# A recurrent layer without GpSimd: the through term on DVE and the output bias on PE

### Which function is being tuned?

```python
residual = x                                   # (1, 4096, 256), already normed
uv = x @ in_proj_w + in_proj_b
u, v = (uv[..., :D], uv[..., D:])
v = jax.nn.silu(v)
v_local = _dwconv(v, conv_w, conv_b)           # depthwise, 3 taps
a = jax.nn.sigmoid(logit_a)
def step(h, vt):
    h = a * h + ssm_b * vt
    return (h, ssm_c * h + ssm_d * vt)
_, y_seq = lax.scan(step, h0, v_local)         # along the 4096 positions
out = u * jax.nn.silu(y_seq)
out = out @ out_proj_w + out_proj_b
h = out + residual
return layernorm(h) * ln_w + ln_b
```

### What was edited?

The scan's input is scaled by b*c (a column `through`, computed once) instead of b, so that the scan yields c*h. DVE's joining operation becomes v*d + c*h, reading v from vT in place, and the buffer dv with GpSimd's multiplication goes. The output bias is added by a matmul of one row (a row of ones by the bias row) ahead of each of the four output tiles of a chunk, in the same accumulation, and GpSimd's addition of the bias goes.

```diff
--- before.py
+++ after.py
@@ -403,7 +403,9 @@
             decays = sb("decays", [P, KD, CH], stack=s2)
             t1 = sb("t1", [P, 2, KD, CH], stack=s2)
             hs = sb("hs", [P, 2, KD, CH], stack=s2)
-            bv, dv = ([W["hT"][:, 4 * par + 2 * m:4 * par + 2 * m + 2, :] for par in range(2)] for m in range(2))
+            through = sb("through", [P, KD], stack=s2)
+            one = sb("one", [1, P], stack=s2)
+            bv = [W["hT"][:, 4 * par:4 * par + 2, :] for par in range(2)]
             oT = t1
             rn = nbuf
             col = lambda j, k: c0[:, j, k:k + 1]
@@ -440,9 +442,10 @@
                         act.wait_ge(sem("conv_done"), n + 2)
                         act.sem_inc(sem("conv_known"), 1)
                         for k in range(KD):
-                            i = nc.scalar.activation(bv[par][:, k, :], vT[:, k, ds(n * CH, CH)], ACT.Copy, scale=col(SB, k))
+                            i = nc.scalar.activation(bv[par][:, k, :], vT[:, k, ds(n * CH, CH)], ACT.Copy, scale=through[:, k:k + 1])
                         i.then_inc(sem("bv_ready"), 1)
 
+                    act.wait_ge(sem("scan_consts"), 1)
                     turned(0, 0)
                     chunk(0, 0)
                     chunk(1, 1)
@@ -478,6 +481,7 @@
                 @block.tensor
                 def _(pe):
                     pe.wait_ge(sem("later_loaded"), 32)
+                    pe.wait_ge(sem("scan_consts"), 1)
 
                     def turn(n, par):
                         pe.wait_ge(sem("normed"), nbase + n + 1)
@@ -499,10 +503,11 @@
                         pe.wait_ge(sem("gated"), n + 1)
                         pe.wait_ge(sem("h_saved"), n)
                         for t in range(TPC):
+                            to = ps[:, 6 - 2 * par + t // 2, (t % 2) * D:(t % 2 + 1) * D]
+                            nc.tensor.matmul(to, one[:, :], ob[0:1, :], start=True, stop=False)
                             for k in range(KD):
-                                i = nc.tensor.matmul(ps[:, 6 - 2 * par + t // 2, (t % 2) * D:(t % 2 + 1) * D],
-                                                     oT[:, par, k, t * P:(t + 1) * P], wo[:, k, :],
-                                                     start=(k == 0), stop=(k == KD - 1))
+                                i = nc.tensor.matmul(to, oT[:, par, k, t * P:(t + 1) * P], wo[:, k, :],
+                                                     start=False, stop=(k == KD - 1))
                         i.then_inc(sem("wo_done"), 1)
 
                     turn(0, 0)
@@ -513,28 +518,6 @@
                         output(2 * i, 0)
                         output(2 * i + 1, 1)
 
-                @block.gpsimd
-                def _(pool):
-                    def terms(n, par):
-                        pool.wait_ge(sem("y_done"), n)
-                        pool.wait_ge(sem("conv_done"), n + 2)
-                        pool.sem_inc(sem("conv_seen"), 1)
-                        for k in range(KD):
-                            i = nc.gpsimd.tensor_tensor(dv[par][:, k, :], vT[:, k, ds(n * CH, CH)], col(SD, k).to_broadcast([P, CH]), ALU.mult)
-                        i.then_inc(sem("dv_ready"), 1)
-
-                    def residual(n, par):
-                        pool.wait_ge(sem("rn_ready"), n + 1)
-                        nc.gpsimd.tensor_tensor(rn[:, par, :, :], rn[:, par, :, :], ob[:, None, :].to_broadcast([P, TPC, D]),
-                                                ALU.add).then_inc(sem("rnb_ready"), 1)
-
-                    with pool.Fori(0, NCH // 2) as i:
-                        terms(2 * i, 0)
-                        terms(2 * i + 1, 1)
-                    with pool.Fori(0, NCH // 2) as i:
-                        residual(2 * i, 0)
-                        residual(2 * i + 1, 1)
-
                 @block.vector
                 def _(dve):
                     s = Steps(dve, sem("scan_start"))
@@ -542,7 +525,10 @@
                     s.add(nc.vector.memset(vT[:, :, 0:1], 0.0))
                     s.add(nc.vector.memset(vT[:, :, T + 1:T + 2], 0.0))
                     s.add(nc.vector.memset(decays[:, :, :], 1.0))
+                    s.add(nc.vector.memset(one[:, :], 1.0))
+                    s.add(nc.vector.tensor_tensor(through[:, :], c0[:, SB, :], c0[:, SC, :], ALU.mult))
                     s.wait()
+                    dve.sem_inc(sem("scan_consts"), 1)
                     dve.sem_inc(sem("conv_done"), 1)
                     dve.sem_inc(sem("y_done"), 1)
                     dve.sem_inc(sem("h_saved"), 1)
@@ -577,9 +563,8 @@
                             steps.add(nc.vector.tensor_tensor_scan(hs[:, par, k, :], decays[:, k, :], bv[par][:, k, :],
                                                                    hs[:, 1 - par, k, CH - 1:CH], ALU.mult, ALU.add))
                         steps.wait()
-                        dve.wait_ge(sem("dv_ready"), n + 1)
                         for k in range(KD):
-                            i = nc.vector.scalar_tensor_tensor(vT[:, k, ds(n * CH, CH)], hs[:, par, k, :], col(SC, k), dv[par][:, k, :],
+                            i = nc.vector.scalar_tensor_tensor(vT[:, k, ds(n * CH, CH)], vT[:, k, ds(n * CH, CH)], col(SD, k), hs[:, par, k, :],
                                                                ALU.mult, ALU.add)
                         i.then_inc(sem("y_done"), 1)
 
@@ -616,7 +601,7 @@
                         gsteps.at = n * (1 + STATS)
                         dve.wait_ge(sem("wo_done"), n)
                         gate(n + 1, 1 - par)
-                        dve.wait_ge(sem("rnb_ready"), n + 1)
+                        dve.wait_ge(sem("rn_ready"), n + 1)
                         dve.wait_ge(sem("wo_done"), n + 1)
                         gsteps.add(nc.vector.tensor_tensor(Hb[:, ds(n * TPC, TPC), :], rn[:, par, :, :],
                                                            ps[:, 6 - 2 * par:8 - 2 * par, :].rearrange("p b (t d) -> p (b t) d", d=D), ALU.add))
```

### What does the profiler show before the change?

One profiled execution on the slowest core, in us unless ns is written; L12 is line 12 of the kernel. 1 busy time (PEld: TensorE's weight loads), 2 busy tenths in 40 slices (PEclk: granted clock), 3 DMA queues, 4 the chain that ended last, 5 costly groups with the idle time before them and its releaser, 6 DMA issues. The chain is left out here.

```text
span 4257.6 us, 76504 instructions
## 1 busy us (share of the span) xinstructions
PE 3917.1 (92%) x25948; PEld 1544.1 (36%) x25948; DVE 3355.8 (79%) x5748; ACT 2494.4 (59%) x4666; POOL 349.6 (8%) x401
## 2 busy tenths in 40 slices
PE   8985798878869999999999999999999999998878
PEld 5643465546412222222222222222222222224546
DVE  3248553327989999999999999999999999973416
ACT  1243112202315888888888888888888888885202
POOL 0013310000550000000000000000000000000001
PEclk9997899878958999999999999999999999999879
DMA  3000003350321101101001011011011011002271
GB/s 95 0 0 0 0 0 118 149 208 22 118 52 23 28 9 27 25 11 27 19 17 27 10 26 27 5 31 27 5 30 28 5 27 31 5 9 85 112 282 40
DMA packets 85534, 187.62 MB, mean 44 GB/s; under 512 B 20472, under 2 KB 45592, under 8 KB 82248
## 3 DMA queue, kind: packets, MB, share of 16 engines
q1 hardware_dynamic: 85320, 184.35, 14.3%
HBM read 162.39 MB, written 17.04 MB: 42 GB/s over the span
## 5 line engine op out<-in xcount | busy, mean ns | idle before, releaser
L1733 DVE TENSOR_REDUCE mp<-ps 128x1 f32<-128x512 f32 x4096 | 2539.8, 683 | 48.6 <-PE ps L1619 31.9
L1538 ACT ACTIVATE pb<-ps 128x512 f32<-128x512 f32 x4096 | 2113.1, 604 | 547.8 <-PE ps L1684 547.6
L1619 PE MATMUL ps<-k_high,q_high 64*128 64x512 bf16 x4096 | 1438.3, 388 | 46.1 <-DMA k_high<-qk_parts 35.0
L1684 PE MATMUL ps<-q_high,k_high 64*128 64x512 bf16 x4096 | 1312.5, 379 | 0.0
L1679 PE MATMUL ps<-q_rest,k_rest 35*128 35x512 bf16 x4096 | 1225.4, 380 | 0.0
L1639 PE MATMUL ps<-pb,vst 128*32 128x512 f32 x8200 | 1092.4, 605 | 0.7 <-ACT pb L1538 0.7
L1679 PEld LDWEIGHTS ps<-q_rest,k_rest 35*128 35x128 bf16 x4096 | 305.2, 93 | 990.2 <-ACT pb L1538 839.0
L1619 PEld LDWEIGHTS ps<-k_high,q_high 64*128 64x128 bf16 x4096 | 383.6, 94 | 647.8 <-DVE mp L1733 494.6
L1684 PEld LDWEIGHTS ps<-q_high,k_high 64*128 64x128 bf16 x4096 | 383.1, 95 | 100.0 <-issue 0.3
L243 ACT ACTIVATE hT<-ps,b 128x512 f32<-128x512 f32 x128 | 87.9, 687 | 312.0 <-PE ps L267 312.0
L1639 PEld LDWEIGHTS ps<-pb,vst 128*32 128x32 f32 x8200 | 161.4, 108 | 236.3 <-ACT pb L1538 197.6
(11 more groups left out here) (307 smaller groups left out, 2668.7 us busy)
## 6 DMA issues: line engine op xcount, KB each, us to landing
ring<-in_e_W SPq DMA_DIRECT2D x16, 2048.0 KB, 18.2
ring_again<-in_e_W SPq DMA_DIRECT2D x16, 2048.0 KB, 19.2
ring<-in_e_Wg SPq DMA_DIRECT2D x8, 2048.0 KB, 22.9
k_high<-qk_parts SPq DMA_DIRECT2D x64, 256.0 KB, 4.2
ring_again<-in_e_Wg SPq DMA_DIRECT2D x8, 2048.0 KB, 22.6
qk_parts<-part SPq DMA_DIRECT2D x32, 384.0 KB, 2.6
k_rest<-qk_parts SPq DMA_DIRECT2D x64, 128.0 KB, 6.0
invb<-inverse_sums SPq DMA_DIRECT2D x32, 256.0 KB
```

What stands on the lines that cost most here:

```text
L1538: nc.scalar.activation(pb[:, (4 * kt + j) % PRING, :], ps[:, SC + j, :], ACT.Exp).then_inc(sem("exp_done"), 1)
L1619: nc.tensor.matmul(ps[:, bank(slot), :], q_high[rows, b, block:block + P], k_high[rows, b, c:c + CH], start=True, stop=True).then_inc(sem( ...
L1684: nc.tensor.matmul(ps[:, SC + j, :], k_high[r:r + ROW_TILE, b, keys], q_high[r:r + ROW_TILE, b, queries], start=False, stop=True).then_inc ...
L1733: nc.vector.tensor_reduce(mp[:, tile, c:c + 1], ps[:, MB + (k + phase) % MRING, :], AX.X, ALU.max).then_inc(sem("slot_used"), 1)
```

### How fast was the old version?

| | |
|---|---|
| median of 3 runs | 4259.91 us (4258.1 to 4259.97) |
| span of the profiled execution | 4257.6 us |
| PE busy | 3917.1 us (92%) |
| DVE busy | 3355.8 us (79%) |
| ACT busy | 2494.4 us (59%) |
| GpSimd (POOL) busy | 349.6 us (8%) |
| PE, DVE, ACT, GpSimd busy in 262 to 345 us | 68.2, 56.6, 48.5, 21.5 us; granted clock 0.91 |
| the same in 368 to 450 us | 35.9, 66.8, 19.1, 37.6 us; granted clock 0.73 |

### What was expected?

DVE was taken to carry most of the scan layer's chain, with PE hardly idle in the output loop. First half 10.4 us saved plus second half 4 (7 less 3 for a cold start) gave 14 us: 4246 us, range 4237 to 4255.

### Did it help?

The kernel now needs 0.82% more time.

The change made the kernel slower: 4293.11 us against 4259.01 us for the kernel before, both medians of 4 runs, ratio 1.0082 (95% interval 1.0069 to 1.0094). That is 34 us more, where 14 us less was forecast.

A forecast was written before the change was run, and what follows sets the result against it.

The forecast's parts named there:

- PE hardly idles any more: Second half, output steps: 24 instead of 16 PE passes, estimated 5.9 us a step against 7.07, saving 7 us.
- the strongest way to the other side: Output loop: PE stays slow, 8.1 us a step, second half loses 7 + 3 us, 4260 us; slower had 0.03.
- DVE beside GpSimd: Scan layer: scans, through terms and gates shorten once GpSimd is away; 10.4 us saved in the first half.
- The last stretch of the first half: Behind the last projection, DVE alone through eight scans and eight through terms: median excess and outliers, about 7.8 us saved.
- the loop over two chunks: First half, about 20.8 us a loop: two scans and two through terms in a chunk's chain, 1.3 us shorter, twice: 2.6 us.

### Why was the prediction wrong?

**The cause.** The kernel became 34 us slower because the output projection ran its whole loop, about 101 us, with TensorE at 1.2 GHz (granted clock 0.50), where before it had a mean granted clock of 0.82, and what held the clock down was the change of operand shape between the one-row bias matmul and the 128-row projection matmuls, twice in each output tile. With the very same bias passes in another order, two together and so half as many changes of shape, the clock rose after 5.5 us and the kernel took 4243.16 us instead of 4293.11. With bias passes of all 128 rows, and no change of shape, it took 4236.95 us, 22 us less than before the change. With 64 rows in place of one, and the changes of shape kept, it took 4289.4 us at the lower clock throughout.

**Where the time went, by parts.** The first half of the layer gained 12.9 us. The second half, from the first output matmul to the next layer's first addition, lost 47.3 us: it took 105.5 us where it had taken 58.3. In it a chunk took 12.6 us. When the loop had been started at the higher clock, by full-row bias passes in its first two chunks, a one-row chunk took 4 x 1.68 = 6.7 us and the second half 58.4 us, as long as before the change. So the lower clock is 5.9 us a chunk, 47 us over eight, and that is the whole loss. With full rows a chunk took 4 x 1.30 = 5.2 us of PE and the second half 52.3 us. So the changes of shape themselves are at most 1.5 us a chunk at the higher clock. The added full-row passes cost 3.0 us in all (the second half took 49.3 us without any bias). The gates became shorter by 1.5 us each, but DVE waited for PE and nothing of that showed.

**The step that failed: "PE hardly idles any more", hence 5.9 us a chunk.** The prediction took a PE without waits to be a PE that keeps nearly its full clock: 5.9 us a chunk is close to 24 passes at the rate of the fast chunks (5.6 us). The trace had PE busy for 82.00 of 82 us at a granted clock of 0.50, and a chunk took 12.6 us. A busy mark in the profile covers the instruction from its start to its end, and the stalls between shapes hide inside it. The Trainium skill, on the page "TensorE: Matmul & The Clock Gate" (Part 1, What's actually happening), says that the throttled state is the default and that activity releases it. The run with full rows agrees (0.50 at the start, 1.00 after 5.3 us of matmuls); in the changed kernel PE was marked busy for about 101 us and the clock was not released.

The trace of before held a warning of this, without any change of shape. In attention PE is marked busy all the time, with passes of one shape (64\*128), and has the lower clock; each weight load waits 0.50 us for DVE:

```profile
1240.00:1260.00 20.00, 20.00 (x35) 3.43 (x34) 20.00 (x34) 0.00 (x0) 0.00 (x0) 0.50 0.00 0
1260.00:1280.00 20.00, 20.00 (x34) 3.33 (x33) 20.00 (x35) 0.00 (x0) 0.00 (x0) 0.50 0.00 0
...
1240.61 0.10 PEld L1619 LDWEIGHTS ps<-k_high,q_high 64*128 64x128 bf16 x1 [0.50 <-DVE mp L1733]
1241.21 0.10 PEld L1619 LDWEIGHTS ps<-k_high,q_high 64*128 64x128 bf16 x1 [0.49 <-DVE mp L1733]
```

A pass starts every 0.60 us there; at the same clock without such waits passes of 512 columns start every 0.43 us (1306 to 1308 us). So a stall that the busy mark hides goes with the lower clock in both places, and in the output loop the change of shape is what makes the stall. And changes of shape do not always go with it: from 1400 to 3000 us attention alternates operands of 64, 35 and 128 rows at a granted clock of 1.00.

**The step that was not there: what a one-row operand does to its neighbours.** The passes were priced by number: 24 instead of 16, each like a projection pass. At the lower clock six passes of one shape took 2.56 us and with two changes of shape 3.15 us, so one change costs 0.29 us; at the higher clock it costs 0.19 us. With 64 rows the tile took the same 3.15 us as with one row, so it is the shape's change and not the number of rows. The weight loads, which otherwise run ahead beside the matmul, stood still for 0.65 us at each change. The Trainium skill states on the page "TensorEngine Tiling (Array Packing)" (Key Properties) that a change of the tiling mode drains TensorE. The weight loads agree with that; that these operands put TensorE into another tiling mode is inferred from their shapes, and no run here shows it.

**The bad case that was named was too mild.** The prediction did name the slow clock as the strongest way to the other side, but gave "slower" a chance of 0.03 and a worst chunk of 8.1 us, from a chunk of before that took 5.41 us for 16 passes. That chunk had a mean granted clock of 0.76 and was no measure of the lower level. All at 1.2 GHz it is 24 x 0.427 = 10.2 us, and 2.4 us for the eight changes of shape, together the 12.6 us measured. The forecast saved 4 us in the second half; it lost 47.

**The step that was right, with a size too small: DVE beside GpSimd.** The prediction put the gain of the first half down to DVE's instructions becoming short once GpSimd is silent, 10.4 us; it was 12.9 us. Scans fell from a median of 1.64 to 1.27 us, the through term from 0.99 to 0.75, the gate from 2.70 to 1.23. With only the through term moved and the bias addition left on GpSimd, the gates stayed at 2.69 us and the scans that met it took up to 3.30 us: it is GpSimd's presence, and the kernel then took 4247.98 us. The Trainium skill, on the page "SBUF — State Buffer" (SBUF: two separate sides), has GpSimd and a VectorE instruction with two SBUF inputs share a pair of ports that one of them holds for its whole instruction while the other is blocked. Gate and scan have two such inputs, and a gate of before agrees:

```profile
390.54 2.35 POOL L528 TENSOR_TENSOR nbuf<-nbuf,ob 128x1024 f32<-128x1024 f32 x1 [4.72 <-ACT nbuf L466]
390.90 3.07 DVE L612 TENSOR_TENSOR t<-vT,uT 128x1024 f32 x1 [0.23 <-PE ps L503]
```

It ended 1.08 us after GpSimd's addition, and a gate takes 1.21 us alone.

The last stretch of the first half, with its last eight scans and eight through terms, was forecast to shorten by 7.8 us and did (34.9 us before, 27.1 after). That it fits to a tenth is partly luck: the terms named, 8 x (0.39 + 0.25) us and two outliers that lie 1.7 and 1.9 us above the median, add up to 8.7.

The term too small was the loop over two chunks: it fell by 2.9 and 2.7 us in its two rounds, not by 1.3. The shorter scans and through terms in the chain gave 1.2 us, close to the forecast. The rest came from PE, whose work the prediction took not to shrink. Behind a wait for the norm of 1.43 us instead of 2.65, the transposes took 1.09 us instead of 1.96, and the projection behind them 7.03 us instead of 7.69: they met the higher clock instead of the lower. Together the rounds and the last stretch gave 13.4 us; the first round began 0.5 us later.

**What stays open.** The whole time varies by up to 10 us between runs of one kernel here (4233 to 4243 us with full rows), while the layer's end was read in one profiled run each. With full rows the layer ended 18.5 us earlier than before and the kernel took 22 us less; the difference lies outside the layer and is not explained. How close together changes of shape may stand before the clock stays low was tried at two spacings only: two changes in six passes kept it down, two in twelve let it rise. Whether it is the stalled time or the shorter runs of one shape between the changes that counts was not separated.

### What carries over to other kernels?

Before adding a small matmul between large ones, look at its operand's rows: if they put it into another shape than its neighbours', fill it up to their shape (here the identity by the replicated bias, at the same number of passes) or gather such matmuls so that the shape changes seldom. Judge a PE-bound stretch by busy time and granted clock together, and price its bad case from passes that ran wholly at the lower clock, not from a chunk with a mixed one. And when DVE works next to GpSimd, compare the minimum of an instruction with its median: the difference is what taking GpSimd away may give, if DVE is what the stretch waits for.

### What did the runs show of the hardware that was not expected?

- The lower clock can last as long as a loop does: about 101 us of PE without a marked wait at 1.2 GHz, and the same one-row passes hold 2.4 GHz to the loop's end if they meet it there (1.68 us a tile against 3.16).
- A change of operand shape costs about 0.29 us at 1.2 GHz with these float32 passes of 256 columns, with 1 row as with 64, and 0.19 us at 2.4 GHz with 1 row.
- An instruction of DVE that meets one of GpSimd can take more than twice its time: a scan 3.34 us instead of 1.25, the gate 3.07 instead of 1.21.
